# Conv and mixture-of-experts kernel: image 1's evictions moved between image 0's token operations on ScalarE, the warm-up matmuls split in two groups, and the first routing one step later

## The chip, the cores and the metric

The kernel runs on all 8 cores of one Trainium2 chip, each on 4 of the 32 images, with no communication between them. The metric is the device time of the slowest core in microseconds. Times are medians of runs; a profile shows one execution with the order of time of every engine.

## The reference, cut to what matters

The input is 32 images of 64 channels, 56 x 56. Two layers follow each other.

```python
# layer 0: 3x3 convolution, padding 1, of quantized input and weight
ws = max(mean(|w|), eps);  dqw = clip(round(w / ws), -1, 1) * ws
amax = max over all images, rows, columns of |x|, per channel
dqx = clip(round(x * 127 / amax), -128, 127) * amax / 127
y = conv(dqx, dqw) + bias
# layer 1: group norm (32 groups of 2 channels), 8 experts and a shared one, residual
t = groupnorm(y) as tokens (T, 64)
probs = softmax(t @ Wg); the best 2 of 8, weights normalized to sum 1
expert e: (silu(t @ w1[e] + b1[e]) * (t @ w3[e] + b3[e])) @ w2[e] + b2[e]
out = y + sum over the 2 experts of gate * expert + shared expert
```

The maximum per channel needs every image before the first one can be quantized, so each core reads all 32 images at the start. Most matmuls are done in two parts: a high part rounded to the type fp32r, and the low rest.

## The kernel before, in words

An image is held as 128 partitions (64 channels for even and for odd rows) by 1568 positions, in 4 tiles of 392. The name of a tile's number is t, the half of the partitions is a.

**Start.** SyncE loads the 32 images, and VectorE reduces each to its maxima (L747, L785, and five pieces at L792); `am_read` counts these reductions. Then come 12 small operations, the quantization of image 0 and the scaled convolution weights `cw` (L840, L848). TensorE waits for `am_read` at 28 of 34 and does 23 matmuls of 128 columns whose result nobody reads (`keep_warm`, L1195); each is two passes in the trace, so it shows 46. They write `ye`, a bank of PSUM that is not in use yet. Then TensorE waits for the weights and does image 0's convolution (`conv_first`, L1096: 24 matmuls on `q_own`, 24 on `q_oth`) and image 1's (again 24 and 24). The two matmuls for the group statistics of image 0 (`group_mean` L1145, `group_var` L1151) stand inside the latter's first half.

**Tokens of image 0.** ScalarE evicts image 0's tiles to `x1` (`evac`, L602), VectorE takes statistics (`stats`, L871), and `apply` (L905) makes the normalized `xn`. From it ScalarE writes the high part of the tokens (`t_high`, L611, 4 tiles by 2 halves) and VectorE behind it the low part (`t_low`, L914). After all eight high parts ScalarE evicts image 1's four tiles (`evac(1, ...)`). VectorE's order is: all low parts, statistics of three tiles of image 1, then `hidden` of step 0.

**The steps.** An image has 36 steps k: 4 of the shared expert (one a tile), then 8 experts a tile. In step k TensorE does `up_u_high(k-1)` (2 matmuls), `up_g(k)` (4), `up_u_low(k)` (2) at L1225, then whatever small matmuls a table puts there, then `down(k-2)` (L1268). ScalarE does `silu(k)` (L676), VectorE `hidden(k)` (L1000), ScalarE `expert_out(k-2)` (L688). Three PSUM slots of two banks are shared: the gate of step k is in slot 2k mod 3, the other in slot (2k+1) mod 3. So `up_u_low(k)` waits for `silu(k-1)`, and `up_g(k)` for `hidden(k-2)`. The convolution of the next image uses the same slots: `up_g(0)` waits until two tiles of image 1 are evicted, `up_u_low(0)` for three, `up_g(1)` for four. `up_g` of steps 0 to 3 also waits for both parts of its tile's tokens.

**The small work.** Bank `aux` holds, one after the other, the results of small matmuls in the order of `AUX_ORDER`; each use waits until ScalarE has copied the one before out. For image 0: `route` (8 matmuls, L1161), `logits` (4 of 2 passes, L1171), then image 1's `group_mean`. The tables FIRST_ROUTE, FIRST_LOGITS, FIRST_TOP, FIRST_GATES and so on give the step at which each piece of image 0's routing stands; `top2` (L933 to L955) are VectorE's twelve operations for the two best experts, GpSimd takes the exponentials (L514), `gates` (L962 on) makes the weights.

Of the kernel before, what the change touches and what calls it, by code (L numbers as in the profile page):

```python
# [33 lines left out]
TILES = 4  # L34
# [17 lines left out]
AM_READS = AM_WHOLE + len(AM_PIECES)  # L52
# [17 lines left out]

FIRST_ROUTE, FIRST_LOGITS = 1, 2
FIRST_TOP, FIRST_GATES, FIRST_GT = (2, 2, 3, 3, 4, 4, 5, 5, 6, 6, 7, 7), (9, 9, 10, 10, 10, 11, 11, 11), 13
FIRST_APPLY, FIRST_HIGH, FIRST_LOW = (7, 8), (8, 9, 10, 11), (9, 10, 11, 12, 13, 13, 14, 15)
FIRST_SHARED, FIRST_MIX, FIRST_EXP = 13, 17, 17

# [9 lines left out]
PROD_RING = 3  # L87
H_RING = 4
DOWN_LAG = 2
WARM_CONV = 23  # L90
GATE, UP = 0, 1
HIGH, LOW = 0, 1

# [45 lines left out]
def on_pool(p, k):  # L139
    return k in POOL_STEPS and not in_tail(p, k) and (p or expert_of(k) == E)  # L140


V_MIXES = [(p, k) for p in range(N_IMG) for k in range(STEPS) if not on_pool(p, k)]
# [45 lines left out]
def conv_moe(nc, x, wT, w13, w2, wg, cb, gns, gnb, b13, b2, group, ident, fold, rev, out):  # L189
    ctx = ExitStack()  # L190
    with ctx:
# [3 lines left out]
        def sem(name):  # L195
            return ctx.enter_context(nc.semaphore(name))
# [127 lines left out]
        am_read = sem("am_read")  # L324
# [36 lines left out]
        mixed_v = sem("mixed_v")  # L361
# [198 lines left out]
        def _(act):  # L560
# [23 lines left out]
            def group_var(n):  # L584

                act.wait_ge(aux_done, aux_use(n, "var") + 1)
                act.activation(gvar[:], aux[:, 0:1], ACT.Identity, bias=eps_sb[:, 0:1]).then_inc(aux_read, 1)  # L587
# [73 lines left out]
                evac(0, 0, t)  # L661
            group_mean(0)
            group_var(0)
            for t in range(TILES):
                for a in range(2):
                    t_high(0, 0, t, a)

# [24 lines left out]
            def body(p, par, prep, ahead):  # L692
                n, npar = p + 1, 1 - par
                at_high = AT_HIGH if p else FIRST_HIGH
                if prep:
                    if p:

                        act.wait_ge(mixed_v, sum(q < p for q, _ in V_MIXES))
                    for t in range(TILES):
                        evac(n, npar, t)  # L700
                for k in range(STEPS):
                    silu(p, k)
                    if p == 0 and k == FIRST_ROUTE:
                        logits_t(0)
                    if p == 0 and k == FIRST_LOGITS:
                        logits(0)
                    if prep and k == AT_MEAN:
                        group_mean(n)
                    if prep and k == AT_VAR:
                        group_var(n)  # L710
                    if prep and k == AT_ROUTE:
                        logits_t(n)
                    if prep and k == AT_LOGITS:
                        logits(n)
                    if k >= DOWN_LAG:
                        expert_out(p, k - DOWN_LAG)
                    if p == 0 and k == FIRST_GT:
                        gate_rows(0)
                    if prep and k in at_high:
                        t_high(n, npar, at_high.index(k) // 2, at_high.index(k) % 2)  # L720
                    if ahead and k in AT_ROUND:
                        x_round(p + 2, AT_ROUND.index(k))
                expert_out(p, STEPS - 2)
                if prep:
                    gate_rows(n)
                expert_out(p, STEPS - 1)
# [364 lines left out]
        def _(pe):  # L1091
# [100 lines left out]
            def keep_warm(times):  # L1192

                for _ in range(times):
                    pe.matmul(ye[:, 0:P], half_sb[:], half_sb[:], start=True, stop=True)  # L1195
# [1 line left out]

            pe.wait_ge(w_in, W_DMAS)
            pe.wait_ge(am_read, AM_WHOLE - 1)
            keep_warm(WARM_CONV)  # L1200

            conv_first()

# [174 lines left out]
```

## Time and profile before

| | us |
|---|---|
| median of 3 runs | 517.34 |
| lowest, highest | 516.06, 519.4 |
| the profiled execution, its time | 518.3 |
| its span on the slowest cores (1 and 4) | 516.2 |
| spans of the other cores | 512.5 to 514.0 |
| TensorE busy, core 4 | 415.1 (80%) |
| VectorE busy | 360.3 (70%) |
| ScalarE busy | 257.4 (50%) |
| GpSimd busy | 222.2 (43%) |

The page is of core 4. The time of an execution is longer than the span from the first to the last instruction of its slowest core, here by 2.1 us. Busy shares are means over stages: TensorE does almost nothing in the first 80 us, while the images are read, and nearly everything after. A row of the order of time gives start and duration in us, the engine, the line of the kernel, the operation, what it writes from what, and in brackets how long the engine stood idle before and what ended that. The rows that the prediction uses stand below.

### The profile page before, as it was taken

What the parts mean: (1) busy time and instruction counts of PE and PEld (TensorE: products, weight loads), DVE (VectorE), ACT (ScalarE), POOL (GpSimd) and SP (SyncE); (2) the same over time, 40 slices, a digit from 0 to 9 for tenths busy, and PEclk for the clock granted to TensorE, in tenths of its full rate; (3) what the DMA queues carried; (4) which work ended last, traced back from release to release, by engine and by line L of the source; (5) the groups of instructions that cost most, each with busy time, mean ns of one, the idle gap of its engine ahead of it and who ended that gap; (6) DMA issues with size and microseconds to landing.
All of it is one profiled execution on the core that took longest, in us unless ns stands there. A gap on an engine that the chain in (4) does not pass through costs nothing.

```text
span 516.2 us, 8102 instructions; the slowest of 8 cores (512.5 to 516.2 us)
## 1 busy us (share of the span) xinstructions
PE 415.1 (80%) x2080; PEld 285.5 (55%) x2080; DVE 360.3 (70%) x488; ACT 257.4 (50%) x360; POOL 222.2 (43%) x213
## 2 busy tenths in 40 slices
PE   0000005788999998999999999999999999999995
PEld 0000005787666655577666666876666656666662
DVE  2669878565788889875896877368767775545555
ACT  0010000555685755446767665458565655665663
POOL 6000000220320579580566596307647871465552
PEclk9999999797999999999999999999999999999998
DMA  7999899420006545567007420840325009123600
GB/s 216 303 333 322 288 313 312 117 65 1 0 1 138 122 109 126 109 147 207 0 30 153 116 47 1 194 97 1 90 52 141 1 28 235 28 70 72 143 16 16
DMA packets 12844, 61.45 MB, mean 119 GB/s; under 512 B 2816, under 2 KB 5504, under 8 KB 10624
## 3 DMA queue, kind: packets, MB, share of 16 engines
q1 hardware_dynamic: 10992, 59.01, 42.7%
q10 hardware_dynamic: 1808, 1.93, 1.3%
q8 instruction: 18, 0.29, 0.3%
q14 instruction: 26, 0.21, 0.2%
HBM read 54.91 MB, written 3.61 MB: 113 GB/s over the span
## 4 chain that ended last, share of the span: by engine, by line
PE 65%; DMA 13%; DVE 12%; issue 5%; ACT 1%; POOL 1%; DVEq 1%; SPq 0%; POOLq 0%; ACTq 0%
PE slot L1225 39%; PE ye L1268 19%; DMA amring<-in_x 13%; PE slot L1096 6%; DVE prod L1024 3%; DVE amall L747 2%; DVE h L1000 2%; PE aux L1161 1%; DVE mstage L1000 1%; DVE amall L792 1%; ACT s L676 1%; PE aux L1171 1%; DVE gr L970 0%; POOL acc L541 0%; PE aux L1182 0%
## 5 line engine op out<-in xcount | busy, mean ns | idle before, releaser
L1225 PE MATMUL slot<-toka,mw 128*128 128x392 f32 x576 | 214.3, 372 | 8.0 <-ACT x L602 3.6
L1225 PE MATMUL slot<-tokb,mw 128*128 128x392 f32 x576 | 197.2, 342 | 0.0
L676 ACT ACTIVATE s<-slot,b_sb 128x784 f32<-128x784 f32 x144 | 131.5, 913 | 93.8 <-PE slot L1225 93.6
L1000 DVE SCALAR_TENSOR_TENSOR h<-slot,b_sb,s 128x784 f32<-128x784 f32 x108 | 111.6, 1033 | 75.8 <-PE slot L1225 59.8
L1225 PEld LDWEIGHTS slot<-toka,mw 128*128 128x128 f32 x576 | 108.9, 189 | 97.5 <-issue 96.7
L541 POOL TENSOR_TENSOR acc<-acc,prod 128x392 f32<-128x392 f32 x80 | 87.7, 1096 | 125.4 <-DVE prod L1024 122.4
L1225 PEld LDWEIGHTS slot<-tokb,mw 128*128 128x128 f32 x576 | 109.4, 190 | 0.0
L1268 PE MATMUL ye<-h,w_sb 128*64 128x392 f32 x428 | 94.0, 518 | 0.3 <-ACT mstage L688 0.3
L688 ACT ACTIVATE ye<-ye,b_sb 128x392 f32<-128x392 f32 x108 | 63.5, 588 | 27.2 <-PE ye L1268 27.2
L747 DVE TENSOR_REDUCE amall<-amring 128x1 f32<-128x1568 f32 x28 | 49.5, 1784 | 16.8 <-DMA amring<-in_x 16.5
L1000 DVE SCALAR_TENSOR_TENSOR mstage<-slot,b_sb,s 128x784 f32<-128x784 f32 x36 | 37.2, 1033 | 24.6 <-PE slot L1225 22.6
L541 POOL TENSOR_TENSOR acc<-acc,pprod 128x392 f32<-128x392 f32 x44 | 46.7, 1062 | 9.0 <-POOL pprod L530 9.0
L502 POOL TENSOR_TENSOR mw<-mstage,mw 128x256 fp32r<-128x256 f32 x9 | 6.3, 740 | 90.7 <-ACT mw L659 90.7
L1024 DVE TENSOR_TENSOR prod<-ye,amring 128x392 f32<-128x392 f32 x63 | 38.5, 620 | 3.7 <-POOL acc L541 1.4
L1195 PE MATMUL ye<-half_sb 128*128 128x128 f32 x46 | 6.8, 321 | 38.1 <-DVE amall L747 38.1
L1190 PE MATMUL aux<-wsum,half_sb 128*128 128x1 f32 x2 | 0.6, 349 | 44.4 <-DVE wsum L767 44.4
L1268 PEld LDWEIGHTS ye<-h,w_sb 128*64 128x64 f32 x428 | 21.2, 134 | 25.6 <-issue 25.3
L1268 PE MATMUL ye<-mstage,w_sb 128*64 128x392 f32 x144 | 31.6, 517 | 1.3 <-ACT mstage L688 0.9
L688 ACT ACTIVATE mstage<-ye,b_sb 128x392 f32<-128x392 f32 x35 | 20.6, 587 | 20.3 <-PE ye L1268 20.0
L530 POOL TENSOR_TENSOR pprod<-ye,amring 128x392 f32<-128x392 f32 x29 | 30.6, 1057 | 0.0
L622 ACT ACTIVATE q_own<-qtmp,magic_sb 128x784 fp32r<-128x784 f32 x6 | 5.6, 944 | 47.2 <-DVE qtmp L823 47.2
L508 POOL TENSOR_TENSOR rstd<-gvar,mhalf_sb 128x1 f32<-128x1 f32 x4 | 2.2, 559 | 60.4 <-ACT gvar L587 60.4
(115 smaller groups left out, 364.9 us busy)
## 6 DMA issues: line engine op xcount, KB each, us to landing
amring<-gates_d SPq DMA_DIRECT2D x32, 784.0 KB, 9.5
amring<-in_x SPq DMA_DIRECT2D x29, 784.0 KB, 7.7
out<-acc SPq DMA_DIRECT2D x16, 196.0 KB, 2.1
xin<-in_x SPq DMA_DIRECT2D x3, 784.0 KB, 7.8
q_oth<-q_own SPq DMA_DIRECT2D x6, 391.5 KB, 5.9
amring<-in_x SPq DMA_DIRECT2D x3, 392.0 KB, 6.9
mstage<-in_w ACTq DMA_DIRECT2D x1, 1152.0 KB, 6.9
amring<-in_x SPq DMA_DIRECT2D x2, 196.0 KB, 6.7
```

The lines of the kernel that those rows point to most:

```text
L502: pool.tensor_tensor(mw[:, e, :, 1, :], mstage[:, e], mw[:, e, :, 0, :].bitcast(F32), ALU.subtract).then_inc(mw_low, 1)
L530: pool.tensor_tensor(pprod[:], ye_sb[k % YE_RING][:], gb[t % 2][:, e - 1, :], ALU.mult).then_inc(mixed_p, 1)
L541: pool.tensor_tensor(acc[t][:], acc[t][:], product(p, k)[:], ALU.add).then_inc(acc_done, 1)
L676: act.activation(s_sb[k % 2][:], g_slot(k)[:, :, 0:TN], ACT.Silu, bias=b13_sb[:, expert_of(k), 0:1]).then_inc(s_done, 1)
L688: act.activation(ye_sb[k % YE_RING][:], y_bank(p, k)[:, 0:TN], ACT.Identity, bias=b2_sb[:, expert_of(k):expert_of(k) + 1]).then_inc(ye_rea ...
L747: dve.tensor_reduce(amall[:, 0, i * AM_RING + j + 1:i * AM_RING + j + 2], amring[:, j, :], AX.X, ALU.max, apply_absolute_value=True).then_ ...
L1000: dve.scalar_tensor_tensor(h_sb[k % H_RING][:], u_slot(k)[:, :, 0:TN], b13_sb[:, expert_of(k), 1:2], s_sb[k % 2][:], ALU.add, ALU.mult).th ...
L1024: dve.tensor_tensor(product(p, k)[:], ye_sb[k % YE_RING][:], gb[t % 2][:, e - 1, :], ALU.mult).then_inc(mixed_v, 1)
L1096: ins = pe.matmul(conv_out[t], cw[:, k, hl, dx].rearrange("p a c -> p (a c)"), (q_own, q_oth)[k][n % 2][:, t * TR:(t + 1) * TR, dx:dx + W] ...
L1195: pe.matmul(ye[:, 0:P], half_sb[:], half_sb[:], start=True, stop=True)
L1225: ins = pe.matmul(out[:, a, 0:TN], mw[:, expert_of(k), w, part, :], tok[par][a][:, tokens(k)], start=start, stop=not start)
L1268: ins = pe.matmul(y_bank(p, k)[a * C:(a + 1) * C, 0:TN], w2_sb[:, expert_of(k), :], h_sb[k % H_RING][:, a, :], start=True, stop=True)
```

## The change

Three edits. The warm-up matmuls are 17 at the same signal as before (`WARM_LOAD`) and 17 more (`WARM_CHAIN`) behind a wait for the last reduction of the maxima; before, they were 23 in one group. ScalarE's evictions of image 1's tiles 0 and 1 go behind the two high parts of tile 0, those of tiles 2 and 3 behind one high part of tile 1 each. The tables for image 0 put `route` at step 2 instead of 1, `logits` at 3 instead of 2, and each of the twelve top-2 operations a step later; the gates stay at steps 9 to 11 and their transposition at 13.

```diff
-FIRST_ROUTE, FIRST_LOGITS = 1, 2
-FIRST_TOP, FIRST_GATES, FIRST_GT = (2, 2, 3, 3, 4, 4, 5, 5, 6, 6, 7, 7), (9, 9, 10, 10, 10, 11, 11, 11), 13
+FIRST_ROUTE, FIRST_LOGITS = 2, 3
+FIRST_TOP, FIRST_GATES, FIRST_GT = (3, 3, 4, 4, 5, 5, 6, 6, 7, 7, 8, 8), (9, 9, 10, 10, 10, 11, 11, 11), 13
...
-WARM_CONV = 23
+WARM_LOAD, WARM_CHAIN = 17, 17
...
-            for t in range(TILES):
+
+            for a in range(2):
+                t_high(0, 0, 0, a)
+            evac(1, 1, 0)
+            evac(1, 1, 1)
+            t_high(0, 0, 1, 0)
+            evac(1, 1, 2)
+            t_high(0, 0, 1, 1)
+            evac(1, 1, 3)
+            for t in range(2, TILES):
                 for a in range(2):
                     t_high(0, 0, t, a)
...
-                if prep:
-                    if p:
-
-                        act.wait_ge(mixed_v, sum(q < p for q, _ in V_MIXES))
+                if prep and p:
+
+                    act.wait_ge(mixed_v, sum(q < p for q, _ in V_MIXES))
                     for t in range(TILES):
                         evac(n, npar, t)
...
-            keep_warm(WARM_CONV)
+            keep_warm(WARM_LOAD)
+            pe.wait_ge(am_read, AM_READS)
+            keep_warm(WARM_CHAIN)
```

ScalarE's order before, from the third high part of image 0's tokens to the silu of step 0 (`toka`, `tokb` are the tokens of the two halves, `x1_1` is image 1 after the convolution):

```order
L611 ACTIVATE toka_0<-xn,gnb_sb 64x392 [waits xn_done]
L611 ACTIVATE tokb_0<-xn,gnb_sb 64x392 [waits xn_done]
L611 ACTIVATE toka_0<-xn,gnb_sb 64x392 [waits xn_done]
L611 ACTIVATE tokb_0<-xn,gnb_sb 64x392 [waits xn_done]
L611 ACTIVATE toka_0<-xn,gnb_sb 64x392 [waits xn_done]
L611 ACTIVATE tokb_0<-xn,gnb_sb 64x392 [waits xn_done]
L602 ACTIVATE x1_1<-slot0,cb_sb 128x392 [waits conv_done] x2
L602 ACTIVATE x1_1<-slot1,cb_sb 128x392 [waits conv_done]
L602 ACTIVATE x1_1<-slot2,cb_sb 128x392 [waits conv_done]
L676 ACTIVATE s_0<-slot0,b13_sb 128x784 [waits g_done]
```

And now, from the first high part on:

```order
L611 ACTIVATE toka_0<-xn,gnb_sb 64x392 [waits xn_done]
L611 ACTIVATE tokb_0<-xn,gnb_sb 64x392 [waits xn_done]
L602 ACTIVATE x1_1<-slot0,cb_sb 128x392 [waits conv_done] x2
L611 ACTIVATE toka_0<-xn,gnb_sb 64x392 [waits xn_done]
L602 ACTIVATE x1_1<-slot1,cb_sb 128x392 [waits conv_done]
L611 ACTIVATE tokb_0<-xn,gnb_sb 64x392 [waits xn_done]
L602 ACTIVATE x1_1<-slot2,cb_sb 128x392 [waits conv_done]
L611 ACTIVATE toka_0<-xn,gnb_sb 64x392 [waits xn_done]
L611 ACTIVATE tokb_0<-xn,gnb_sb 64x392 [waits xn_done]
L611 ACTIVATE toka_0<-xn,gnb_sb 64x392 [waits xn_done]
L611 ACTIVATE tokb_0<-xn,gnb_sb 64x392 [waits xn_done]
L685 ACTIVATE s_0<-slot0,b13_sb 128x784 [waits g_done]
```

The four evictions have moved ahead of six, five and four of the eight high parts; all twelve still stand ahead of the silu.

TensorE's order before, around image 1's group mean (`aux<-mv`), at the end of step 3:

```order
L1225 MATMUL slot1<-toka_0,mw 128x392 [waits s_done]
L1225 MATMUL slot1<-tokb_0,mw 128x392
L1145 MATMUL aux<-mv,group_sb 128x1 [waits aux_read,mean_done]
L1268 MATMUL ye<-h_1,w2_sb 64x392 [waits h_done,ye_read]
L1268 MATMUL ye<-h_1,w2_sb 64x392
```

And now at the same place (the lines of the changed kernel lie 8 to 10 further down, L1179 for L1171):

```order
L1235 MATMUL slot1<-toka_0,mw 128x392 [waits s_done]
L1235 MATMUL slot1<-tokb_0,mw 128x392
L1179 MATMUL aux<-fold_sb,lgT 98x64 [waits aux_read]
L1179 MATMUL aux<-fold_sb,lgT 98x64 x3
L1153 MATMUL aux<-mv,group_sb 128x1 [waits aux_read,mean_done]
L1278 MATMUL ye<-h_1,w2_sb 64x392 [waits h_done,ye_read]
L1278 MATMUL ye<-h_1,w2_sb 64x392
```

The logits (`aux<-fold_sb`) have moved from step 2, where a down projection of `h_0` followed them, to step 3, where the group mean, which waits for `aux_read`, follows them directly.

## Rows read from the trace of the kernel before

**Rows 1.** The page, section 2: granted TensorE clock in 40 slices of 12.9 us.
```profile
PEclk9999999797999999999999999999999999999998
```

**Rows 2.** The spans and mean granted clocks of three cores.
```profile
core 1: 516.2 us, clock 0.990
...
core 4: 516.2 us, clock 0.983
...
core 7: 514.0 us, clock 0.996
```

**Rows 3.** TensorE on core 4: start, duration (us), line, operation, count, idle before.
```profile
83.06 6.83 PE L1195 MATMUL ye<-half_sb 128*128 128x128 f32 x46 [38.06 <-DVE amall L747]
93.74 7.32 PE L1096 MATMUL slot<-q_own,cw 128*128 128x392 f32 x24 [3.84 <-DVE cw L840]
100.90 4.60 PE L1096 MATMUL slot<-q_oth,cw 128*128 128x392 f32 x24
...
110.23 4.60 PE L1096 MATMUL slot<-q_oth,cw 128*128 128x392 f32 x24
118.20 0.66 PE L1225 MATMUL slot<-toka,mw 128*128 128x392 f32 x1 [3.37 <-ACT x L602]
...
125.07 0.35 PE L1225 MATMUL slot<-toka,mw 128*128 128x392 f32 x1
...
126.15 0.82 PE L1171 MATMUL aux<-fold_sb,lgT 128*98 128x64 f32 x8
...
129.44 0.88 PE L1268 MATMUL ye<-h,w_sb 128*64 128x392 f32 x4
```

**Rows 4.** The same of core 1.
```profile
95.42 6.20 PE L1096 MATMUL slot<-q_own,cw 128*128 128x392 f32 x24 [3.27 <-DVE cw L840]
...
118.80 0.42 PE L1225 MATMUL slot<-toka,mw 128*128 128x392 f32 x1 [3.38 <-ACT x L602]
...
129.07 0.88 PE L1268 MATMUL ye<-h,w_sb 128*64 128x392 f32 x4
```

**Rows 5.** The same of core 7.
```profile
94.46 4.67 PE L1096 MATMUL slot<-q_own,cw 128*128 128x392 f32 x24 [2.61 <-DVE cw L840]
98.97 4.61 PE L1096 MATMUL slot<-q_oth,cw 128*128 128x392 f32 x24
...
127.10 0.88 PE L1268 MATMUL ye<-h,w_sb 128*64 128x392 f32 x4
```

**Rows 6.** Stretches, core 4 then core 1: busy per engine (count), clock, DMA share, GB/s.
```profile
88.00:89.00 1.00, 1.00 (x11) 1.00 (x11) 1.00 (x3) 0.00 (x0) 0.00 (x0) 1.00 1.03 212
...
120.00:121.00 1.00, 1.00 (x5) 1.00 (x4) 0.49 (x2) 0.76 (x1) 0.00 (x0) 0.58 0.00 0
```

**Rows 7.** ScalarE on core 4, columns as in rows 3.
```profile
111.26 0.62 ACT L611 ACTIVATE toka<-xn,gnb_sb 64x392 fp32r<-64x392 f32 x1 [1.72 <-DVE xn L905]
...
116.99 2.02 ACT L602 ACTIVATE x<-slot,cb_sb 128x392 f32<-128x392 f32 x4
119.94 0.91 ACT L676 ACTIVATE s<-slot,b_sb 128x784 f32<-128x784 f32 x1 [0.93 <-PE slot L1225]
...
127.07 0.38 ACT L579 ACTIVATE lg<-aux 98x256 f32<-98x256 f32 x1
```

**Rows 8.** VectorE on core 4.
```profile
85.35 3.85 DVE L792 TENSOR_REDUCE amall<-amring 128x1 f32<-128x784 f32 x5
...
117.60 0.63 DVE L914 SCALAR_TENSOR_TENSOR tokb<-xn,gnb_sb,tokb 64x392 fp32r<-64x392 f32 x1
118.26 1.50 DVE L871 BATCH_NORM_STATS2 st<-x 128x6 f32<-128x392 f32 x3
121.33 1.03 DVE L1000 SCALAR_TENSOR_TENSOR h<-slot,b_sb,s 128x784 f32<-128x784 f32 x1 [1.57 <-PE slot L1225]
...
147.11 0.17 DVE L962 TENSOR_SCALAR den<-ew 98x32 f32<-98x32 f32 x1
```

**Rows 9.** GpSimd on core 4.
```profile
138.37 6.47 POOL L514 TENSOR_TENSOR ew<-e_sb,dl 98x8 f32<-98x8 f32 x4
```

## The prediction

> **What bounds the kernel now.** I read first the spans of the cores, then the clock row of the page, then TensorE's order of time on three cores, and last what ScalarE and VectorE do beside it. The spans [rows 2]: cores 1 and 4 end together at 516.2 us, core 7 at 514.0, so two cores with different histories set the time. The clock row [rows 1] shows TensorE's granted clock at its lower level only in two short places near 90 and 120 us; from there on TensorE has work nearly all the time, and it bounds everything up to the tail. The change acts ahead of that: from the last reduction of the maxima to the third step of image 0's experts. What is won there moves everything behind it: the span minus the start of the second down projection is 516.2 - 129.44 = 386.8 us on core 4, 516.2 - 129.07 = 387.1 on core 1 and 514.0 - 127.10 = 386.9 on core 7 [rows 2 to 5], the same within 0.3 us although the cores came there at different times. So I reckon from the start of the convolution to that down projection (L1268) and add 387.
>
> That stretch takes 129.44 - 93.74 = 35.70 us on core 4, 129.07 - 95.42 = 33.65 on core 1 and 127.10 - 94.46 = 32.64 on core 7 [rows 3 to 5]. Two things differ. First the convolution's first 24 matmuls: 7.16 us from start to start on core 4 (93.74 to 100.90), 4.51 on core 7 (94.46 to 98.97), which is 0.188 each. TensorE had stood idle 3.84, 3.27 and 2.61 us before them on cores 4, 1 and 7; on core 7 alone the clock had stayed at 2.4 GHz. Second the first steps of the experts: they follow an idle 3.37 us in which TensorE waits for ScalarE's evictions of image 1's convolution (L602) and run partly at 1.2 GHz.
>
> **The warm-up groups.** Before, 23 matmuls (46 passes) fill 83.06 to 89.89 [rows 3]. Now 17 (34 passes) start at the same signal; at the mean of 0.148 us a pass they end at 88.1, and since the first passes are the slow ones somewhat later, at most near 89. The second 34 start when the last reduction is read, 85.35 + 3.85 = 89.20 [rows 8]. At the late rate, 11 passes in a microsecond [rows 6], they take 3.1 to 3.7 us and end at 92.3 to 93.0; at the mean rate 5.05 us, 94.3. The convolution could start at 93.74. So TensorE's gaps are near 1 us each, well under the 2.61 us that core 7 survived, and the start of the convolution moves by nothing to +0.6 us; I take nothing, since the late rate is the nearer row. The matmuls write the bank of ye, which nothing else uses yet. The gain is the first 24 matmuls at 4.51 us: 2.65 us on core 4, none on core 7. What follows was at the full clock on all three: from 100.90 to the end of image 1's convolution at 110.23 + 4.60 = 114.83 it is 13.93 us. The weights' low part and the shifted copies for those later matmuls must be there up to 2.65 us sooner; TensorE shows no wait for them on core 7, which already ran so. I take no cost.
>
> **The evictions between the token operations.** Call the end of image 1's convolution E (114.83 on core 4). Before, ScalarE did eight token parts from 111.26 (E - 3.57), then four evictions to 119.01, and TensorE started at 118.20, with the second eviction's end [rows 3, 7]. Now the first two evictions stand behind two parts. A part goes each 0.645 us and an eviction each 0.48, from (2.02 - 0.59)/3 = 0.48 with 0.59 as the length of one. So ScalarE reaches the first at 112.55; its tile was done at 110.23 + 4.60/4 + a little, 111.5, and the later tiles also lead by about a microsecond each. No wait arises, the second eviction ends at 113.6, and step 0 starts at E without the 3.37 us of idling.
>
> Now what is late next. All of ScalarE's twelve instructions still stand ahead of silu of step 0: 111.26 + 8 x 0.645 + 4 x 0.49 = 118.4, silu 0.91, released 119.45 = E + 4.6. TensorE does steps 0 and 1 up to the last part that needs silu: 12 matmuls, 2.3 us, to E + 2.3. It then idles 2.3 us, does 4 matmuls (0.75), and waits again, now for VectorE. VectorE subtracts each low part behind its high part (L914, 0.62 us). It used to end at 118.23 [rows 8]; the last high part now ends at 118.4 instead of 116.97, so the last low part ends at 119.07, the three statistics behind it (1.50) at 120.6, and hidden of step 0 (1.03) at 121.65. The gate matmuls of step 2, which wait for that, start at 121.8 = E + 7.0, after a second idle time of about 1.5 us. From the same matmuls at 125.07 to the second down projection it is 4.37 us before [rows 3]. To this comes the routing (8 matmuls, 1.5 us), which stood ahead of them and now stands behind.
>
> **The routing one step later.** The routing itself is moved, not added. But the logits of image 0 now stand right ahead of image 1's group mean on TensorE, in the same step and the same bank aux: the mean must wait until ScalarE has read the logits. Before, the logits' matmuls ended at 126.15 + 0.82 = 126.97 and the copy ran from 127.07 to 127.45 beside a down projection, which did not wait for it [rows 3, 7]. Now TensorE waits about 0.57 us (0.10 + 0.38 + a release), and the down projection, whose result ScalarE and the tail of the step want, is queued behind. VectorE's top-2 operations move by one step with it; the exponentials on GpSimd end at 138.37 + 6.47 = 144.84 [rows 9] and a step later (8 matmuls and a down projection, 8 x 0.188 + 0.88 = 2.4 us) would be 147.2, against the denominator at 147.11 [rows 8]: some 0.1 us late, on VectorE, while TensorE has work. I take none. SyncE's and GpSimd's orders do not move.
>
> At the full clock E to the second down projection is thus 7.0 + 4.37 + 1.5 + 0.57 = 13.4 us.
>
> **The clock in these steps.** Before, on core 4 the 24 matmuls from 118.20 to 125.07 took 6.87 us against 4.51 at the full clock, a loss of 2.36. On core 1 the same matmuls and the 4.37 us behind them took 129.07 - 118.80 = 10.27, a loss of 1.39. Does the lower clock still come? Neither new idle time (2.3, 1.5 us) is as long as the one core 7 survived. But on core 1 the clock fell only at 120.4, 1.6 us after TensorE had resumed at 118.80 [rows 4, 6]: so it is not the single gap that decides, but how much stood idle shortly before, and 3.8 us out of 4.7 is more than the 3.38 us that did it there. I take a fall, at the mean of the two losses, 1.9 us (1.4 to 2.4), hence 15.3 us. The Trainium skill (TensorE: Matmul & The Clock Gate, section "Why this matters for your kernels") advises to leave no long idle gap between bursts; read as a rule on single gaps, it would leave the clock up and the sum at 13.4. Core 1 speaks against that reading.
>
> **The sum.** Start of the convolution to the second down projection: 4.51 + 13.93 + 15.3 = 33.75 us on every core. Against 33.65 on core 1 that is +0.1 (516.3), against 35.70 on core 4 it is -1.95 (514.3), against 32.64 on core 7 +1.1 (515.1); the others ended below 514.0 or at it and stay under core 1. The idle 3.37 us and the slow convolution come back as two waits for silu and hidden, one for the bank, and a clock that falls again. The slowest core stays where it is. The profiled execution took 518.3 us around its span of 516.2; the median of the three is 517.34, 1.0 lower. So 517.34 + 0.1 = **517.4 us**.
>
> **Rivals.** *The clock stays up in the token steps* (for it: each gap is shorter than core 7's 2.61 us; against it: core 1's late fall). Then 4.51 + 13.93 + 13.4 = 31.85, core 1 ends 1.8 us earlier and is still the slowest at 514.4: 515.5 us. Chance 0.17.
> *The second warm-up group itself runs at the lower clock*, and the convolution queues behind it: its 34 passes take twice 3.4 us, end at 96.1 instead of under 93.74, and the convolution starts 2.4 us late on such a core. It decides once the group ends after 93.7, that is above 0.13 us a pass. With the rest as forecast: 519.8 us, slower than before. For it: 0.148 is the mean over the whole group of before; against it: that mean holds the first, slow passes. Chance 0.06.
> *The change does not bring step 0 forward*, since ScalarE, in order, stands at an eviction whose tile is late and holds the token parts behind it. It needs a tile over 1 us later than read above; then core 1 wins only in its convolution (its first 24 matmuls took 118.80 - 95.42 - 13.93 - 3.38 = 6.07 us, now 4.51) and pays the bank's wait of 0.57: 1.0 less, 516.3 us. Chance 0.04.
> *Forecast:* 0.70. Left 0.03 for things not seen.
>
> **Range and chances.** The loss at the lower clock (1.4 to 2.4) gives 516.9 to 517.9, the start of the convolution up to +0.6. Runs of before spread from 516.06 to 519.4, so a median of a few wanders by about 1. With the warm case, 515.5, inside and most of the late group, 519.8, outside, the range is 515.0 to 519.2. A change under about 1% (5.2 us) cannot be told from none. No case reaches that: all the idle time and lost clock the change can touch is 3.84 + 3.37 + 2.65 + 2.36 = 12.2 us on the worst core, and the chain through silu and hidden takes most of it back. Faster by over 1%: 0.03; within 1%: 0.94; slower: 0.03.
>
> **What would show it.** The first 24 convolution matmuls in 4.5 us on all cores, gaps ahead of them under 1.5 us; the experts' first matmul right behind the convolution, then two waits near 2.3 us (on ACT s) and 1.5 us (on DVE h), and one of 0.5 us ahead of the group mean; a granted clock of 0.5 between and behind the two waits. If the clock row shows full speed there, or if the waits are missing because silu comes sooner, the forecast fails towards faster; if the convolution starts more than a microsecond after its weights, towards slower.

## The result: 0.3% slower, and the profile after

The changed kernel takes 1.0032 times the time of the kernel before, with a 95% interval of 1.002 to 1.0045 over 16 runs of each. That is 1.7 us more than the 517.34 us shown, 519.0. (The plain median of the changed kernel's 16 runs, 519.77, holds three executions of 545 to 563 us that a slower state of the chip had lengthened; the ratio leaves them out.) The forecast was 517.4 in a range of 515.0 to 519.2.

From the page of the changed kernel: the span, each engine's busy time with its share and count, and the granted clock in 40 slices, as in [rows 1].

```profile
span 518.1 us, 8147 instructions; the slowest of 8 cores (515.0 to 518.1 us)
PE 417.1 (81%) x2102; PEld 285.4 (55%) x2102; DVE 360.9 (70%) x488; ACT 257.1 (50%) x360; POOL 222.8 (43%) x213
PEclk9999999997999999999999999999999999999999
```

One of the two slow places of [rows 1] is gone, the one near 90 us, where the convolution begins; the one near 120 us, in the first steps of the experts, is still there. TensorE's order of time on the slowest core, number 6, in the columns of [rows 3]:

```profile
84.52 6.16 PE L1203 MATMUL ye<-half_sb 128*128 128x128 f32 x34 [38.72 <-DVE amall L755]
90.88 4.03 PE L1203 MATMUL ye<-half_sb 128*128 128x128 f32 x34 [0.20 <-DVE amall L800]
95.27 4.67 PE L1104 MATMUL slot<-q_own,cw 128*128 128x392 f32 x24 [0.36 <-DVE cw L848]
99.78 4.61 PE L1104 MATMUL slot<-q_oth,cw 128*128 128x392 f32 x24
...
108.24 0.35 PE L1159 MATMUL aux<-dev,group_sb 128*128 128x1 f32 x2 [0.31 <-DVE dev L895]
...
109.65 4.59 PE L1104 MATMUL slot<-q_oth,cw 128*128 128x392 f32 x24
114.08 0.34 PE L1235 MATMUL slot<-toka,mw 128*128 128x392 f32 x1
...
118.78 0.42 PE L1235 MATMUL slot<-toka,mw 128*128 128x392 f32 x1 [2.20 <-ACT s L685]
...
121.12 0.66 PE L1235 MATMUL slot<-toka,mw 128*128 128x392 f32 x1 [1.39 <-DVE h L1008]
...
128.56 0.82 PE L1179 MATMUL aux<-fold_sb,lgT 128*98 128x64 f32 x8
130.12 0.35 PE L1153 MATMUL aux<-mv,group_sb 128*128 128x1 f32 x2 [0.73 <-ACT lg L579]
130.51 0.88 PE L1278 MATMUL ye<-h,w_sb 128*64 128x392 f32 x4
```

To be seen: the two warm-up groups; the gap ahead of the convolution down to 0.36 us (3.84 in [rows 3]); the first 24 matmuls 4.51 us apart; step 0 right behind the convolution; and then four waits, 0.31, 2.20, 1.39 and 0.73 us, where one of 3.37 stood. Stretches of the same core, columns as in [rows 6]:

```profile
118.00:120.00 2.00, 0.95 (x4) 0.66 (x4) 1.97 (x5) 1.44 (x2) 0.00 (x0) 0.93 0.00 0
120.00:121.00 1.00, 0.00 (x0) 0.00 (x0) 1.00 (x3) 0.00 (x0) 0.00 (x0) 0.50 0.00 0
...
124.00:127.00 3.00, 3.00 (x11) 1.81 (x9) 0.00 (x0) 0.50 (x1) 0.00 (x0) 0.58 0.00 0
127.00:129.00 2.00, 2.00 (x16) 1.95 (x15) 1.03 (x1) 1.06 (x2) 0.00 (x0) 1.00 0.00 0
```

The 0.93 of the first row puts the fall to the lower level, 0.50, at 119.7, just as the second wait begins (119.73 to 121.12), and after 127 the clock is back at 1.00. The clock falls once on each of the eight cores, but not at the same place. On cores 4, 6 and 7 it falls behind the first wait, before the second has begun or as it begins; on cores 0, 1, 2, 3 and 5 during the second wait or within 0.5 us behind it. Core 4 shows it most plainly: the 0.69 puts its fall at 117.4, behind the first wait, which was over at 117.05, and ahead of the second, which began at 118.4:

```profile
117.00:118.00 1.00, 0.95 (x4) 0.87 (x4) 1.00 (x3) 0.71 (x1) 0.00 (x0) 0.69 0.00 0
```

**The account.** I cut each core's span at three points: cs, the start of the convolution; E, the end of image 1's convolution; d, the start of the second down projection; and as a check behind them the twelfth down projection, d'. These are means over the eight cores of one profiled execution each, in us:

| | cs to E | of it first 24 | E to d | d to d' | d to the end | cs to the end |
|---|---|---|---|---|---|---|
| before | 19.91 | 5.91 | 13.77 | 24.52 | 386.87 | 420.56 |
| after | 18.97 | 4.51 | 15.95 | 25.00 | 387.38 | 422.29 |
| difference | -0.94 | -1.40 | +2.18 | +0.48 | +0.51 | +1.73 |

When cs comes differs from core to core and run to run (92.1 to 95.4 us in the two kernels, 89.4 to 95.4 in e3 below), and its mean is 93.6 us before and 93.7 after, so "cs to the end" is the measure for the small effects below. Its +1.73 us matches the timed +1.7. On the slowest core the same sum reads: core 6 begins at 95.27, core 1 before at 95.42 [rows 4], then 35.24 us to d against 33.65, then 387.59 against 387.13; together 518.1 against 516.2.

### The profile page after: what moved, and what is told of

Its sections match the earlier page's. It is cut to its first block, busy times and chain, and to the rows that moved or that the text cites. A ratio compares the mean times of both kernels' runs of the same rounds, so it can differ in the third digit from the quotient of the medians.

```text
span 518.1 us, 8147 instructions; the slowest of 8 cores (515.0 to 518.1 us)
## 1 busy us (share of the span) xinstructions
PE 417.1 (81%) x2102; PEld 285.4 (55%) x2102; DVE 360.9 (70%) x488; ACT 257.1 (50%) x360; POOL 222.8 (43%) x213
## 4 chain that ended last, share of the span: by engine, by line
PE 60%; DVE 14%; DMA 14%; issue 6%; ACT 2%; POOL 1%; DVEq 1%; SPq 0%; POOLq 0%; ACTq 0%
PE slot L1235 36%; PE ye L1278 18%; DMA amring<-in_x 14%; PE slot L1104 4%; DVE prod L1032 3%; DVE h L1008 3%; DVE amall L755 2%; DVE mstage L1008 1%; PE aux L1169 1%; POOL acc L541 1%; ACT s L685 1%; DVE gr L978 1%; ACT x L602 0%; DVE amall L800 0%; PE aux L1179 0%
## 5 line engine op out<-in xcount | busy, mean ns | idle before, releaser
L1203 PE MATMUL ye<-half_sb 128*128 128x128 f32 x68 | 10.2, 322 | 38.9 <-DVE amall L755 38.7
L1278 PEld LDWEIGHTS ye<-h,w_sb 128*64 128x64 f32 x428 | 21.3, 135 | 26.1 <-issue 25.7
L1203 PEld LDWEIGHTS ye<-half_sb 128*128 128x128 f32 x68 | 9.9, 236 | 39.1 <-issue 39.1
```

The lines of the kernel that those rows point to most:

```text
L1278: ins = pe.matmul(y_bank(p, k)[a * C:(a + 1) * C, 0:TN], w2_sb[:, expert_of(k), :], h_sb[k % H_RING][:, a, :], start=True, stop=True)
```

## The experiments

My theory after the result: the warm-up groups win a little, the evictions between the token parts win much, and the third edit, the tables, costs more than both win. A rival: the evictions are a poor trade, since silu and hidden take the idle time over, and the tables are nearly neutral, as the prediction had it. All values are means over the cores of one profiled execution, as in the table. Three kernels with the same orders in the token steps, the changed one and e4 and e12 below, took 15.95, 15.58 and 15.69 us from E to d, since the lower clock lasts longer on some cores in one execution and on others in the next; so a difference of up to 0.4 us in E to d shows nothing by itself where the clock falls. A kernel without an interval was timed once.

**1. Which edit does what.** e1 is the changed kernel with the old tables:

```diff
-FIRST_ROUTE, FIRST_LOGITS = 2, 3
-FIRST_TOP, FIRST_GATES, FIRST_GT = (3, 3, 4, 4, 5, 5, 6, 6, 7, 7, 8, 8), (9, 9, 10, 10, 10, 11, 11, 11), 13
+FIRST_ROUTE, FIRST_LOGITS = 1, 2
+FIRST_TOP, FIRST_GATES, FIRST_GT = (2, 2, 3, 3, 4, 4, 5, 5, 6, 6, 7, 7), (9, 9, 10, 10, 10, 11, 11, 11), 13
```

> The change with its routing tables put back (route at step 1, logits at 2, top-2 from step 2); warm-up groups and evictions stay. My theory (waits, bank, VectorE's crowded step, clock): the 8 routing matmuls fall into the wait for hidden of step 0, the wait ahead of image 1's group mean (0.73) goes, and the 0.5 us that the down projections lose near step 11 goes. Start of the convolution to the second down projection: 34.9 us (mean of the cores of the change) becomes about 34.9 - 1.4 - 0.7 = 32.8, with less idle time before it perhaps a shorter slow clock too; time about 2.6 us below the change, near 516.5. Rival (the tables cost nothing, the evictions and the clock alone do it): the stretch stays within 0.5 us of 34.9 and the time within 0.5 of the change.

Measured: E to d 11.83, d to d' 24.52, cs to the end 417.72; 0.994 of the time before (0.992 to 0.996). TensorE on core 0:

```profile
116.65 0.42 PE L1235 MATMUL slot<-toka,mw 128*128 128x392 f32 x1 [2.21 <-ACT s L685]
...
117.08 0.34 PE L1169 MATMUL aux<-toka,wg_r 128*128 128x392 f32 x1
...
120.14 0.82 PE L1179 MATMUL aux<-fold_sb,lgT 128*98 128x64 f32 x8
120.89 0.88 PE L1278 MATMUL ye<-h,w_sb 128*64 128x392 f32 x4
...
123.23 0.28 PE L1153 MATMUL aux<-mv,group_sb 128*128 128x1 f32 x2
123.44 0.88 PE L1278 MATMUL ye<-h,w_sb 128*64 128x392 f32 x4
```

The eight routing matmuls (`wg_r`) now run in the very time in which TensorE waited for hidden of step 0, so that wait is gone, and a down projection stands between the logits and the group mean, so the bank's wait is gone. I had expected these two waits, 2.1 us of the stretch, and some 2.6 us in all; it is 4.6, and the clock makes most of the difference, as part 2 shows. Of the two other edits alone, e2 is the kernel before with the two warm-up groups:

```diff
-            keep_warm(WARM_CONV)
+            keep_warm(WARM_LOAD)
+            pe.wait_ge(am_read, AM_READS)
+            keep_warm(WARM_CHAIN)
```

> The kernel before with the two warm-up groups alone. My theory: the first 24 convolution matmuls take 4.5 us on all cores (before: 6 to 7.2 on seven of them), the stretch from the convolution's start to image 1's convolution's end is 18.97 us as in the change (not 18.44, since the deviation on VectorE takes 0.7 us there), the rest is as before, so the stretch to the second down projection is 32.6 to 33.6 against 33.5 to 35.7 before; time 0.8 to 1.2 us below before. Rival (the second group delays the convolution or costs elsewhere): no gain or a loss.

Measured: cs to E 18.95, E to d 14.03, cs to the end 419.98; 0.9977 (0.9962 to 0.9992). The convolution wins 0.96. E to d is 0.26 longer, since the clock stayed low for longer on cores 1, 3 and 6 (14.7 to 14.9 us there, 13.4 to 13.7 on the others); that is no more than executions differ by. One rival to the reading "two groups" was not tested: a single longer group of 34 matmuls at the first signal might do the same, and on six of the changed kernel's eight cores the two groups run without a visible break. And e8 is the evictions alone, with the old tables and one group of 23, here against e1:

```diff
-            keep_warm(WARM_LOAD)
-            pe.wait_ge(am_read, AM_READS)
-            keep_warm(WARM_CHAIN)
+            keep_warm(23)
```

> The kernel before with the evictions moved alone (old tables, 23 warm-up matmuls in one group). My theory: the first 24 convolution matmuls are slow again on most cores (about 6 us), convolution's end to the second down projection is as in e1_old_tables, 11.35 without and 12.6 with a fall of the clock (kernel before 13.65): so the evictions alone give 1 to 2.3 us. Rival (they only work together with the warm-up groups): 13.6 or more.

Measured: E to d 11.50, cs to the end 418.16. So, from 420.56: warm-up groups alone -0.6, evictions alone -2.4, both -2.8, and the new tables on top of both +4.6, which is 422.29. The rival falls: the evictions are the good edit, the tables the bad one. What the new tables would do to the kernel before, without the other two edits, was not measured.

**2. How much of it is the clock.** e3 is the changed kernel with unread matmuls in the two waits, 18 and 10 passes, into the same idle bank:

```diff
+FILL_SILU, FILL_HIDDEN = 9, 5
...
+                    if p == 0 and k == 2:
+                        keep_warm(FILL_HIDDEN)
                     up_g(p, k)
+                    if p == 0 and k == 1:
+                        keep_warm(FILL_SILU)
                     up_u_low(p, k)
```

> The change, with 9 and 5 matmuls of 128 columns whose result nobody reads placed on TensorE ahead of its two waits in steps 1 and 2. My theory (the clock falls since TensorE stands idle there): no core shows the granted clock at 0.5 in the token steps, and from the gate matmuls of step 2 to the second down projection it is 6.6 to 6.9 us on every core, against 8.4 (three cores) and 9.1 to 9.4 (five cores) in the change. Rival (the clock is not set by these waits, or the extra matmuls hold the engine longer than the wait): as in the change, or later by the matmuls' length.

Measured: E to d 13.73 on every core, cs to the end 420.27. TensorE on core 6:

```profile
115.61 2.17 PE L1204 MATMUL ye<-half_sb 128*128 128x128 f32 x18
117.98 0.42 PE L1236 MATMUL slot<-toka,mw 128*128 128x392 f32 x1 [0.20 <-ACT s L686]
...
118.77 1.27 PE L1204 MATMUL ye<-half_sb 128*128 128x128 f32 x10
120.31 0.42 PE L1236 MATMUL slot<-toka,mw 128*128 128x392 f32 x1 [0.27 <-DVE h L1009]
```

and stretches of the same core, the granted clock ahead of the last two columns:

```profile
118.00:120.00 2.00, 2.00 (x14) 1.85 (x14) 2.00 (x4) 0.64 (x1) 0.00 (x0) 1.00 0.00 0
120.00:122.00 2.00, 1.73 (x11) 1.72 (x11) 1.76 (x4) 0.59 (x1) 0.00 (x0) 1.00 0.03 8
```

The useful matmuls wait as long as ever, 115.61 to 117.98 and 118.77 to 120.31, but the clock stays at 1.00. So 15.95 - 13.73 = 2.2 us of the changed kernel's E to d was the lower clock (1.9 and 2.0 by e4's and e12's E to d), and the rest of what it has over e1 is the waits themselves. The same fill with the old tables, where one wait is left, is e7 (e1 and the second of the two insertions above):

> The change with the routing tables of before (e1_old_tables) and 9 unread matmuls ahead of its one wait for silu of step 0. My theory: the clock stays at its upper level on all cores (in e1_old_tables three of eight fell), 11.35 us from the convolution's end to the second down projection everywhere; time 0.3 to 0.6 us under e1_old_tables, so some 3.4 us under the kernel before. Rival: the filling matmuls delay the step or the slowest core is set by when its images arrive, and nothing is gained.

Measured: E to d 11.34 on every core, cs to the end 417.17; 0.9922 (0.9897 to 0.9947). In e1, where the one wait of 2.21 us is left, the clock had fallen on cores 1, 3 and 7 only.

The tables' cost can now be put together. Warm against warm, E to d is 13.73 - 11.34 = 2.4: the wait for hidden that the routing no longer covers, 1.4, and the bank's wait, 1.0 with what it delays. The rest of the 4.6 is clock, (15.95 - 13.73) - (11.83 - 11.34) = 1.7, and 0.5 behind d. The clock's share is the least sure of these, for the reason given above.

**3. The 0.5 us behind d.** With the new tables the last two top-2 operations fall in step 8, beside image 1's `apply`. VectorE on core 6 of the changed kernel:

```profile
145.13 1.03 DVE L1008 SCALAR_TENSOR_TENSOR h<-slot,b_sb,s 128x784 f32<-128x784 f32 x1
146.07 0.41 DVE L961 TENSOR_REDUCE mx<-eq 98x32 f32<-98x256 f32 x1
146.58 0.43 DVE L963 TENSOR_TENSOR oh<-eq,mx 98x256 f32<-98x256 f32 x1
147.12 0.69 DVE L913 TENSOR_SCALAR xn<-x,gmean,gain 128x784 f32<-128x784 f32 x1
147.72 1.03 DVE L1008 SCALAR_TENSOR_TENSOR h<-slot,b_sb,s 128x784 f32<-128x784 f32 x1
```

and core 4 before, at the same place:

```profile
144.06 1.03 DVE L1000 SCALAR_TENSOR_TENSOR h<-slot,b_sb,s 128x784 f32<-128x784 f32 x1
145.01 0.68 DVE L905 TENSOR_SCALAR xn<-x,gmean,gain 128x784 f32<-128x784 f32 x1
146.16 1.03 DVE L1000 SCALAR_TENSOR_TENSOR h<-slot,b_sb,s 128x784 f32<-128x784 f32 x1 [0.48 <-ACT s L676]
```

Before, VectorE had 0.48 us to spare here and waited for the silu; now the two operations fill that and more, and hidden starts 147.72 - 130.51 = 17.21 us after d, against 146.16 - 129.44 = 16.72. e4 empties step 8 by packing three operations into steps 4 and 6:

```diff
-FIRST_TOP, FIRST_GATES, FIRST_GT = (3, 3, 4, 4, 5, 5, 6, 6, 7, 7, 8, 8), (9, 9, 10, 10, 10, 11, 11, 11), 13
+FIRST_TOP, FIRST_GATES, FIRST_GT = (3, 3, 4, 4, 4, 5, 5, 6, 6, 6, 7, 7), (9, 9, 10, 10, 10, 11, 11, 11), 13
```

> The change, with the twelve top-2 operations at steps 3,3,4,4,4,5,5,6,6,6,7,7, so that none stands beside the second half of image 1's normalization in step 8. My theory: the 0.5 us by which the down projections behind step 11 come later than before (24.99 against 24.53 us after the second one) comes from VectorE's step 8, and goes. Rival (it comes from the exponentials on GpSimd, which start later and hold the denominator): it stays at 0.4 to 0.5.

Measured: d to d' 24.73, between 25.00 and 24.52. Down projections of this kernel on core 0, the 8th, 9th, 11th and 12th of image 0:

```profile
143.39 0.88 PE L1278 MATMUL ye<-mstage,w_sb 128*64 128x392 f32 x4
146.12 0.88 PE L1278 MATMUL ye<-h,w_sb 128*64 128x392 f32 x4
...
150.97 0.88 PE L1278 MATMUL ye<-h,w_sb 128*64 128x392 f32 x4
153.40 0.88 PE L1278 MATMUL ye<-mstage,w_sb 128*64 128x392 f32 x4
```

From the 11th to the 12th it is 2.44 us in the kernel before, 2.89 in the changed one and 2.44 here; from the 8th to the 9th 2.51, 2.51 and 2.73 (means over the cores, and each core agrees within 0.03). So the changed kernel loses its 0.45 to 0.48 us in that one interval, where the late hidden operations reach TensorE, and emptying step 8 takes all of it away. The 0.2 that is left in e4 is another loss: step 6 now holds three top-2 operations, hidden of step 7 starts 140.44 - 128.68 = 11.76 us after d instead of 139.50 - 127.95 = 11.55 (core 0 of both), and the 9th down projection comes later. The three operations in step 4 cost nothing.

**4. The wait for the deviation.** A wait of 0.31 us that I had not forecast stands ahead of the group variance on TensorE. What it waits for took 0.69 us on VectorE, here on core 6 of the changed kernel:

```profile
107.08 0.69 DVE L894 TENSOR_TENSOR dev<-mv,gmean 128x1 f32<-128x1 f32 x1 [0.98 <-ACT gmean L579]
```

GpSimd on that core was subtracting meanwhile:

```profile
102.15 5.61 POOL L502 TENSOR_TENSOR mw<-mstage,mw 128x256 fp32r<-128x256 f32 x8 [1.06 <-ACT mw L659]
```

Both end at 107.76 to 107.77. The same operation takes 0.16 us on core 4 before, where GpSimd had ended 2 us earlier:

```profile
108.20 0.16 DVE L886 TENSOR_TENSOR dev<-mv,gmean 128x1 f32<-128x1 f32 x1 [0.98 <-ACT gmean L579]
```

GpSimd there:

```profile
100.62 5.61 POOL L502 TENSOR_TENSOR mw<-mstage,mw 128x256 fp32r<-128x256 f32 x8 [1.06 <-ACT mw L659]
```

e12 makes GpSimd do the last two of its nine subtractions after the low token parts:

```diff
+        LATE_LOW_W = 2
...
             for e in range(NE):
+                if e == NE - LATE_LOW_W:
+                    pool.wait_ge(consts, N_CONST)
+                    std(0)
+                    pool.wait_ge(tl_done, low_parts(0, TILES, 1))
                 pool.wait_ge(mw_high, 1 if e < FIRST_LOW_W else 2)
...
-            std(0)
```

> The change with the late subtractions on GpSimd alone. My theory: the deviation takes 0.16 us, no wait ahead of the group variance, convolution's start to end 18.45 instead of 18.97 on every core, the token steps as in the change. Rival (it was the start of the convolution at full clock, not GpSimd, that made it long): 18.97 stays.

Measured: cs to E 18.45 instead of 18.97, cs to the end 421.31, 1.0 less. VectorE on core 7:

```profile
105.79 0.16 DVE L897 TENSOR_TENSOR dev<-mv,gmean 128x1 f32<-128x1 f32 x1 [0.98 <-ACT gmean L582]
```

and GpSimd:

```profile
100.82 4.22 POOL L512 TENSOR_TENSOR mw<-mstage,mw 128x256 fp32r<-128x256 f32 x6 [1.05 <-ACT mw L662]
```

With GpSimd done at 105.04 the deviation takes 0.16 us again and the wait is gone. Of the 1.0 us, 0.52 is this; the other half lies in the clock's part of E to d, which varies between executions (15.69 against 15.95), and behind d. The Trainium skill (SBUF — State Buffer, section "SBUF: two separate sides") says that a VectorE instruction with two inputs in SBUF and a GpSimd instruction that reads SBUF exclude each other through a shared pair of ports, held for the whole instruction. `dev` has two such inputs, and the traces agree: it ends with GpSimd's last subtraction, 0.5 us late.

**5. Only the mean later.** The bank's wait can be moved away by giving the group mean its own step:

```diff
+FIRST_MEAN, FIRST_DEV = 4, 5
...
-                    if prep and k == AT_MEAN:
+                    if prep and k == (AT_MEAN if p else FIRST_MEAN):
...
-                    if prep and k == AT_DEV:
+                    if prep and k == (AT_DEV if p else FIRST_DEV):
```

> The change, with image 1's group mean at step 4 and its deviation at step 5. My theory (the mean waits 0.73 us because the logits stand right ahead of it in the same bank): the wait goes, image 0's convolution end to the second down projection is 0.7 to 0.9 us shorter on cores with the same slow clock (14.5 against 15.3, 15.3 to 15.8 against 16.0 to 16.6), and the group variance at step 6 may wait up to 0.7 for the deviation, as in e5_pipe. Rival (the wait only moves): the sum of both stretches is unchanged.

Measured: E to d 14.82, 1.1 less, but d to d' 26.09, 1.1 more, and cs to the end 422.21, unchanged. TensorE on core 0:

```profile
135.63 0.35 PE L1160 MATMUL aux<-dev,group_sb 128*128 128x1 f32 x2 [0.75 <-DVE dev L896]
```

The wait of 0.73 on the bank came back as one of 0.75 on the deviation, which VectorE now reaches later. The rival of this expectation holds: the wait was only moved, and the mean itself with it from ahead of d to behind it.

**6. Taking the waits away.** e5 brings silu and hidden of the first steps forward instead: ScalarE does silu 0 and 1 ahead of the token parts of tiles 2 and 3, VectorE hidden 0 to 2 between the low parts, with the statistics of image 1 behind; routing and mean stand later still.

```diff
+            for t in range(2, TILES):
+                silu(0, t - 2)
+                for a in range(2):
+                    t_high(0, 0, t, a)
...
-FIRST_ROUTE, FIRST_LOGITS = 2, 3
+FIRST_ROUTE, FIRST_LOGITS = 3, 4
+FIRST_AGGR, FIRST_MEAN, FIRST_DEV = 3, 4, 5
...
+            apply(0, 0, 3, first=True)
+            hidden(0, 0)
+            for a in range(2):
+                t_low(0, 0, 2, a)
+            hidden(0, 1)
...
+            hidden(0, 2)
+            for t in range(TILES):
+                stats(1, 1, t)
```

> The change, reordered: ScalarE does the silu of steps 0 and 1 ahead of the high parts of tiles 2 and 3, VectorE does hidden of steps 0, 1, 2 between the low parts and the statistics of image 1 behind them, the routing stands at step 3, the logits at 4, image 1's mean behind the down projection of step 4. My theory (what stops TensorE is that all token parts stand ahead of the first silu and hidden): convolution's end to the second down projection is 9.2 to 9.8 us on every core (change: 15.95 in the mean, kernel before: 13.77), the granted clock never falls, the time is 4 to 5 us below the kernel before, near 513.2. Rival (VectorE's or ScalarE's work in these steps is the bound and the order does not matter): 11.3 us or more, and no better than with the old tables (515.4).

Measured: E to d 9.64 on every core, with the one wait of 1.48 us and no fall of the clock; d to d' 26.97; cs to the end 417.88; 0.9947 (0.9927 to 0.9966). E to d is 6.3 us shorter than in the changed kernel, but d to d' is 2.45 longer than before, so the time is no better than that of e1 with its 0.994: the stretch came as expected, the 513.2 us did not. TensorE on core 0:

```profile
116.90 0.42 PE L1254 MATMUL slot<-toka,mw 128*128 128x392 f32 x1 [1.48 <-ACT toka L613]
...
131.02 0.35 PE L1178 MATMUL aux<-dev,group_sb 128*128 128x1 f32 x2 [0.74 <-DVE dev L902]
```

Of the 2.45, 0.9 is the logits and the mean, which now stand behind d and only moved there (2nd to 4th down projection, 5.76 against 4.88). 1.0 is the wait for the deviation and what it delays (4th to 5th, 3.54 against 2.56), 0.45 is what part 3 tells of, since the last two top-2 operations stand in step 8 here too, and 0.1 is one interval ahead of it. e6 adds the split of e12:

> As e5_pipe, and GpSimd does the last two of its nine subtractions for the experts' low weights only behind image 0's rstd and the low parts of the tokens. My theory (the deviation, 0.70 us instead of 0.16 on VectorE, is held by GpSimd's subtraction until that ends): it takes 0.16 again, the wait of 0.31 ahead of the group variance goes, convolution's start to end is 18.44 to 18.5 us instead of 18.97, and rstd and what follows come 0.5 us sooner. Rival (the long deviation has another cause): 0.7 us and 18.97 stay. The time is 0.3 to 0.5 us under e5_pipe, if the late subtractions hold nothing up.

Measured: cs to E 18.45, cs to the end 417.30; 0.9918 (0.9894 to 0.9941). e9 also puts the deviation ahead of hidden of step 4 and the top-2 operations in steps 4 to 7, three to a step:

```diff
-FIRST_AGGR, FIRST_MEAN, FIRST_DEV = 3, 4, 5
+FIRST_AGGR, FIRST_MEAN, FIRST_DEV = 3, 4, 4
...
-FIRST_TOP, FIRST_GATES, FIRST_GT = (4, 4, 5, 5, 5, 6, 6, 6, 7, 7, 8, 8), (9, 9, 10, 10, 10, 11, 11, 11), 13
+FIRST_TOP, FIRST_GATES, FIRST_GT = (4, 4, 4, 5, 5, 5, 6, 6, 6, 7, 7, 7), (9, 9, 10, 10, 10, 11, 11, 11), 13
...
+                    if p == 0 and k == FIRST_DEV:
+                        deviation(n)
```

> As e6_pipe_pool, with image 1's deviation on VectorE ahead of hidden of step 4 and the twelve top-2 operations at steps 4,4,4,5,5,5,6,6,6,7,7,7. My theory (what e5 and e6 lost behind the second down projection beside moved work is the wait of 0.74 for the deviation and 0.5 behind the crowded step 8): both go, the second to the twelfth down projection is 25.7 us instead of 26.97, the span minus the convolution's start 416.1 instead of 417.3, the time near 512.8, over 5 us below the kernel before. Rival (the loss sits elsewhere): 26.5 or more, and no faster than e6_pipe_pool.

Measured: d to d' 26.63, cs to the end 417.08; 0.9915 (0.9892 to 0.9938). I had expected d to d' at 25.7 and missed. The wait for the deviation went, and a new one came, for hidden, behind the denser top-2 operations (core 0):

```profile
138.97 0.41 PE L1259 MATMUL slot<-toka,mw 128*128 128x392 f32 x1 [0.79 <-DVE h L1011]
```

e10 takes the small, sure things together: the old tables, the warm-up groups, the moved evictions, one fill of 18 passes in the wait for silu, and GpSimd's split.

> e7_old_tables_fill with the late subtractions on GpSimd of e6_pipe_pool. My theory: the two gains add up, convolution's start to end 18.45 us, to the second down projection 29.8, span minus the convolution's start 416.7 in the mean; the time near 514.0. Rival: GpSimd's late subtractions hold step 4 up and it is no faster than e7.

Measured: cs to E 18.45, E to d 11.35, cs to the end 416.48; 513.35 us against 517.67 beside it, 0.9913 (0.9892 to 0.9933). From the kernel before it is 2.8 us to e1 by the two good edits, 0.55 to e7 by the fill and 0.7 to here by the split, 4.1 in all. That these add up is no accident of subtraction: the split's part had been measured apart, 0.6 from e5 to e6 and 1.0 in e12, and from these parts 416.7 had been forecast. It is the shortest of all kernels in "cs to the end", and 1.2% below the changed kernel; against e6 and e9 the timed runs can't tell it apart. All eight cores lie at 11.34 to 11.37 for E to d: with the clock at its upper level there on every core, what sets them apart is mostly when they start (91.7 to 95.3).

## Why the prediction was right or wrong, point by point

The whole change came out 1.6 us above the central 517.4 and at 519.0 inside the range. Its sum from the start of the convolution to the second down projection was 33.75; measured 18.97 + 15.95 = 34.92, and behind it 0.5 more. That 519.0 lies inside the range is not the sum's merit: the three terms that were missed all point towards slower, and what held them was the room left for the spread of runs.

- **Warm-up groups: right.** The first 24 matmuls took 4.51 us on all eight cores, as forecast, with a gap of at most 0.37 us ahead of them. The durations were longer than forecast: the first group took 6.2 us on core 6 instead of 5.05, the second 4.03 instead of 3.1 to 3.7, so the gaps were 0.20 and 0.36 us instead of near 1. The second group did not hold up the convolution.
- **"I take no cost" for the rest of the convolution: wrong, +0.5.** The step took 13.93 us from core 4, where the convolution starts slow, and said that TensorE shows no wait on core 7. It does, and that core's rest takes 14.5. TensorE on core 7 before:

```profile
107.44 0.35 PE L1151 MATMUL aux<-dev,group_sb 128*128 128x1 f32 x2 [0.32 <-DVE dev L887]
```

  VectorE there:

```profile
106.27 0.70 DVE L886 TENSOR_TENSOR dev<-mv,gmean 128x1 f32<-128x1 f32 x1 [0.98 <-ACT gmean L579]
```

  On the other cores the slow start had let GpSimd finish first; a fast start on every core meets its subtractions everywhere. e12 shows the cause.
- **Step 0 at E, and two waits of 2.3 and 1.5 us: right.** They were 2.2 and 1.4; the gate matmuls of step 2 came at 121.12, which is E + 6.9 (E is 109.65 + 4.59 = 114.24), against E + 7.0.
- **The bank's wait: right in place, small in size.** 0.73 instead of 0.57 in the row, and 1.0 on the path: from the logits to the second down projection it is 130.51 - 128.56 = 1.95 us, where e1 spends 0.75 on the logits (120.14 to 120.89) and 0.21 on the mean (123.23 to 123.44).
- **The clock: right that it falls, 2.2 instead of 1.9, its reason only in part.** It fell on all eight cores, and E to d was 15.3 to 16.6 us against 13.73 with the clock up; the 0.3 is no more than executions differ by. The reason given was that the two idle times add up. That fits five cores; on cores 4, 6 and 7 the clock fell before or as the second wait began, and in e1 one wait of 2.21 us did it on three of eight cores. So a single wait of 2.2 us is enough on some cores, and the second brought down the rest. The Trainium skill's advice (TensorE: Matmul & The Clock Gate, section "Why this matters for your kernels"), read as a rule on single gaps, would have left it up: both gaps, 2.20 and 1.39 us, are shorter than the 2.61 us that core 7 survived [rows 5]. The measurement decides against that reading, and with it against the first rival. The row that the prediction set against it, core 1, was weak support: its single gap was 3.38 us long, and the 0.58 of [rows 6] puts the fall at 120.16, 1.4 us after TensorE had resumed and not 1.6.
- **"I take none" for the top-2 one step later: wrong, +0.5.** I looked only at the exponentials and the denominator, on which nothing waits. What counted were the two operations that fall into step 8 beside `apply`, and the 0.48 us of slack there. The step summed what moved but did not look at what it moved into.
- **The size of the whole.** 0.5 for the deviation, 15.95 - 15.3 = 0.65 for bank and clock together, and 0.5 behind d make the 1.6, within 0.1. What the prediction never asked is what the third edit is worth by itself: the routing matmuls are work that needs nothing but tokens, and at step 1 they stand exactly where TensorE waits for hidden. It costed them as moved, "not added", and missed that they leave a wait uncovered; its own sum holds the wait of 1.5 and the routing's 1.5 as two terms one behind the other.

Of the rivals, the late second group did not occur, as the gap of 0.36 us shows, and neither did evictions that hold ScalarE up. ScalarE on core 6 of the changed kernel:

```profile
111.96 1.06 ACT L602 ACTIVATE x<-slot,cb_sb 128x392 f32<-128x392 f32 x2
112.92 0.61 ACT L611 ACTIVATE toka<-xn,gnb_sb 64x392 fp32r<-64x392 f32 x1
113.43 0.57 ACT L602 ACTIVATE x<-slot,cb_sb 128x392 f32<-128x392 f32 x1
```

ScalarE goes through the evictions with no idle time in brackets, and the second ends at 113.02, ahead of E.

## What to carry to other kernels

When several edits come together, cost each against the others' result: work that waits for nothing belongs in the waits that are left, and an edit that moves it out of one costs the whole wait, and the clock with it. When a stage gets faster, read the core that already ran that fast and look for waits in its rows; there the next collision is already visible. A wait that no edit can remove can still be filled with matmuls that nobody reads, which here kept the clock up for 0.55 to 2.2 us.

## What the runs showed of the hardware

One gap of 2.2 us brought the clock down on three of eight cores in e1 and on one of eight in e8, though a single one of 2.61 us had not on core 7 of the kernel before; one of 1.48 us, in e5, did so on none. With a second gap of 1.4 us only 0.7 us of matmuls behind the first, the clock fell on eight of eight cores, on three of them before or as the second gap began. And a VectorE operation on 128 x 1 numbers took 0.61 to 0.70 us instead of 0.16 on the eight cores of the changed kernel while GpSimd subtracted beside it, and cost TensorE 0.5 us, though neither VectorE nor GpSimd was near being the bound.
